# Attention product computed transposed and in split precision, with a ones column for the denominator

### Which function is being tuned?

```python
x = _layernorm(x + _L0_gnn_ref(x, adj, W_lang, W_grav, W_V, W_O, gate_logit, log_sigma))
x = _layernorm(x + _L1_gnn_ref(x, wq1, wk1, adj, bm1))
x = _layernorm(x + _L2_gnn_ref(x, wq2, wk2, adj, bm2))
x = _layernorm(x + _L3_gnn_ref(x, adj, adj, bias3))

# the first: two kernels K_l (cosine) and K_g (Gaussian), masked by adj, rows normalised
    K = w_l * K_l + (1.0 - w_l) * K_g
    return einsum('bne,fe->bnf', einsum('bnm,bmd->bnd', K, v), W_O)

# the second and third, the ones that the change acts on
def _L1_gnn_ref(x, wq, wk, wm, bm):
    q = jnp.einsum('c,bcn->bn', wq, x)
    k = jnp.einsum('c,bcn->bn', wk, x)
    scores = q[:, None, :] + k[:, :, None]
    scores = jnp.where(scores > 0, scores, NEG_SLOPE * scores)
    att = jax.nn.softmax(scores, axis=-1)
    agg = jnp.einsum('bcn,bmn->bcm', x, att)
    out = jnp.einsum('oc,bcm->bom', wm, agg) + bm[None, :, None]
    return jax.nn.relu(out)

# the fourth
    W = support * kernel
    out = jnp.einsum('bnf,nm->bmf', x, W) + bias
```

### Which lines change?

The attention product is turned round: the attention values are now the stationary operand, in tiles of 128 x 128, and `y_out` moves past them, so the result has the attention's columns on its partitions and 258 columns (256 and two more) in one bank. `y_out` gets a column of ones on either side (written once by GpSimd, ON), so the denominator comes out as one column of the same product. Attention values and Y are split into high and low parts (AH on ScalarE and AL on GpSimd; YA and YB now on VectorE too), and three products in fp32r take the place of one in fp32, the third with the attention's low part. VectorE takes the reciprocal of the denominator column (RC), ScalarE scales while it evicts (EV), and TensorE transposes the result back (UT) into the two Y banks, from which STA reads. DEN, DS and RES are gone. There are four sets of attention buffers instead of three, and the orders of all engines but SyncE's are new. The core of the diff, with the last lines of TensorE's old and new order:

```diff
 
 ORDERS = {
...
-    QT.0.1.0 DEN.1.0.1 U.1.0.1.1 QK.0.1.1 U.0.1.0.0 QT.0.1.1 DEN.0.1.0 U.0.1.0.1 YA.1.1.0 YB.1.1.0 YA.1.1.1 YB.1.1.1
-    QK.1.1.0 U.0.1.1.0 QT.1.1.0 DEN.0.1.1 U.0.1.1.1 QK.1.1.1 U.1.1.0.0 QT.1.1.1 DEN.1.1.0 U.1.1.0.1 L3.0.0 U.1.1.1.0
...
+    QK.0.1.1 AC.1.0.1.0 UT.1.0.0 AC.1.0.1.1 QT.0.1.1 L3.0.0 YA.1.1.0 AC.1.0.1.2 YB.1.1.0 AC.1.0.1.3 QK.1.1.0 UT.1.0.1
+    AC.0.1.1.0 QT.1.1.0 AC.0.1.1.1 YA.1.1.1 YB.1.1.1 AC.0.1.1.2 QK.1.1.1 AC.1.1.0.0 QT.1.1.1 AC.0.1.1.3 AC.1.1.0.1
+    UT.0.1.1 AC.1.1.0.2 AC.1.1.0.3 AC.1.1.1.0 UT.1.1.0 AC.1.1.1.1 L3.0.1 AC.1.1.1.2 AC.1.1.1.3 UT.1.1.1 L3.1.0 L3.1.1
...
 PAIRS = 2
+IN_PARTS = {(p, layer, h) for p in range(PAIRS) for layer in range(2) for h in range(2)}
...
-        if s == "L3" or s == "U" and a[2] == 1:
-            return kind == ("U" if first(pair) else "GP"[a[0] if s == "L3" else a[1]])
+        if s == "L3":
+            return kind == ("U" if first(pair) else "GP"[a[0]])
+        if s == "AC":
+            return kind == ("U" if first(pair) else "GP"[a[1]]) and a[2] % 2 == n
         if kind == "P":
...
         if kind == "Y":
-            return s in ("YA", "YB") or s == ("QK", "QT")[n] or s == "DEN" and n == 0 or early and a[0] == 2 + n
+            return s in ("YA", "YB", "UT") or s == ("QK", "QT")[n] or early and a[0] == 2 + n
         return s == "WO" and a[0] == 2 + n
...
-        y_out = [sb("y_out", [P, 2, KD, YW]), sb("y_out_late", [P, 2, KD, YW], over="wg_h")]
+        y_out = [sb("y_out", [P, 2, KD, YS], F32R), sb("y_out_late", [P, 2, KD, YS], F32R, over="wg_h")]
...
-        k_exp = [sb("k_exp", [P, D]), sb("k_exp_2", [P, D], over="z_l"), sb("k_exp_3", [P, D], over="kt_h")]
-        att = [sb("att", [P, KD, D]), sb("att_2", [P, KD, D], over="z_h"), sb("att_3", [P, KD, D], over="lang")]
-        den_sum = [sb("den_sum", [P, D]), sb("den_sum_2", [P, D], over="z_l", part=ROW), sb("den_sum_3", [P, D], over="kt_h", part=ROW)]
-        inv_den_bc = [sb("inv_den_bc", [P, D]), sb("inv_den_bc_2", [P, D], over="z_l", part=3 * ROW),
-                      sb("inv_den_bc_3", [P, D], over="kt_l", part=ROW)]
-        u = [sb("u", [P, NT, D]), xt_in, sb("u_3", [P, NT, D])]
+        k_exp = [sb("k_exp", [P, D]), sb("k_exp_1", [P, D]), sb("k_exp_2", [P, D], over="z_l"), sb("k_exp_3", [P, D], over="kt_h")]
+        att = [sb("att", [P, KD, D]), sb("att_1", [P, KD, D]), sb("att_2", [P, KD, D], over="z_h"), sb("att_3", [P, KD, D], over="lang")]
+        ut = [sb("ut", [P, KD, N]), sb("ut_1", [P, KD, N]), sb("ut_2", [P, KD, N], over="xt_in"), sb("ut_3", [P, KD, N])]
+        qk = sb("qk", [P, PAIRS, 2, KD, 2])
+        inv_den = sb("inv_den", [P, PAIRS, 2, KD])
 
 
         wo_h, wo_l = sb("wo_h", [P, KD, D], F32R, over="y_out"), sb("wo_l", [P, KD, D], F32R)
         wv0_h, wv0_l = sb("wv0_h", [P, KD, D], F32R), sb("wv0_l", [P, KD, D], F32R)
+
+        y_low = [sb("y_low", [P, 2, KD, YW], F32R, over="wo_l"), sb("y_low_late", [P, 2, KD, YW], F32R, over="wl_h")]
+        att_h = [sb("att_h", [P, KD, D], F32R, over="wo_l", part=4 * 2 * KD * YW), sb("att_h_1", [P, KD, D], F32R), sb("att_h_2", [P, KD, D], F32R, over="xt_h"),
+                 sb("att_h_3", [P, KD, D], F32R, over="xt_l")]
+        att_l = [sb("att_l", [P, KD, D], F32R, over="att"), sb("att_l_1", [P, KD, D], F32R, over="att_1"), sb("att_l_2", [P, KD, D], F32R, over="att_2"),
+                 sb("att_l_3", [P, KD, D], F32R, over="att_3")]
...
-        summed = Signal(sem("summed"), "POOL", ("DS",))
-        inverted = Signal(sem("inverted"), "ACT", ("DEN",))
+        att_hi = Signal(sem("att_hi"), "ACT", ("AH",))
+        att_lo = Signal(sem("att_lo"), "POOL", ("AL",), 2)
+        y_hi = Signal(sem("y_hi"), "ACT", ("YA", "YB"), 2, units=IN_PARTS)
+        den_known = Signal(sem("den_known"), "DVE", ("RC",))
+        one_set = Signal(sem("one_set"), "POOL", ("ON",))
         x_biased = Signal(sem("x_biased"), "ACT", ("XB",), 2)
         out_biased = Signal(sem("out_biased"), "POOL", ("LB",), 2)
...
-        def y_cols(layer, ot):
-
-            at = (2 if layer == 0 else 0) + ot * P
-            return slice(at, at + P)
+        def y_whole(pair):
+
+            return y_out[pair][:, :, :, 2:2 + YW]
+
+        def y_moved(layer):
+
+            return slice(4, 6 + N) if layer == 0 else slice(0, 2 + N)
+
+        def y_low_cols(layer):
+
+            return slice(2, 2 + N) if layer == 0 else slice(0, N)
+
+        def agg_cols(layer):
+
+            return slice(0, N) if layer == 0 else slice(2, 2 + N)
+
+        def den_col(layer):
+
+            return slice(N, N + 1) if layer == 0 else slice(0, 1)
 
         def q_at(layer):
...
+        def in_parts(pair, layer, h):
+
+            return (pair, layer, h) in IN_PARTS
+
+        def q_and_k(pair, layer, h):
+
+            if in_parts(pair, layer, h):
+                return qk[:, pair, h, :, :]
+            return f32(y_whole(pair)[:, h, :, q_at(layer):q_at(layer) + 2])
...
-            return 1 + h if pair else 0
+            return 2 * pair + h
...
-            def apply(pair, layer, h, c):
+            def accumulate(pair, layer, h, m):
                 n = att_set(pair, h)
-                for i in (2 * c, 2 * c + 1):
-                    pe.wait_ge(att_val.sem, att_val.after(pair, ("AV", layer, h, c), i % 2 + 1))
-                    for ot, b in enumerate(u_banks(pair, h)):
-                        if i == 0:
-                            take(b, pair, ("U", layer, h, 1))
-                        mm = pe.matmul(b.t[:], y_out[pair][:, h, i, y_cols(layer, ot)], att[n][:, i, :],
-                                       start=i == 0, stop=i == KD - 1)
-                        if i == KD - 1:
-                            mm.then_inc(b.full, 1)
-
-            def den(pair, layer, h):
-
-                take(yb[0], pair, ("DEN", layer, h))
-                pe.wait_ge(summed.sem, summed.after(pair, ("DS", layer, h)))
+                b = u_banks(pair, h)[m % 2]
+                take(b, pair, ("AC", layer, h, m))
+                if layer == 0:
+                    pe.wait_ge(one_set.sem, one_set.after(pair, ("ON", 0)))
+                c = slice(m * P, (m + 1) * P)
+                whole, part = b.t[:, 0:YW], b.t[:, agg_cols(layer)]
+                moved = [y_out[pair][:, h, i, y_moved(layer)] for i in range(KD)]
+                if not in_parts(pair, layer, h):
+                    for i in range(KD):
+                        pe.wait_ge(att_val.sem, att_val.after(pair, ("AV", layer, h, i // 2), i % 2 + 1))
+                        mm = pe.matmul(whole, att[n][:, i, c], f32(moved[i]), start=i == 0, stop=i == KD - 1)
+                else:
+                    for i in range(KD):
+                        pe.wait_ge(att_hi.sem, att_hi.after(pair, ("AH", layer, h, i // 2)))
+                        pe.matmul(whole, att_h[n][:, i, c], moved[i], start=i == 0, stop=False)
+                        pe.matmul(part, att_h[n][:, i, c], y_low[pair][:, h, i, y_low_cols(layer)], start=False, stop=False)
+                    for i in range(KD):
+                        pe.wait_ge(att_lo.sem, att_lo.after(pair, ("AL", layer, h, i // 2), i % 2 + 1))
+                        mm = pe.matmul(whole, att_l[n][:, i, c], moved[i], start=False, stop=i == KD - 1)
+                mm.then_inc(b.full, 1)
+
+            def turn(pair, layer, h):
                 n = att_set(pair, h)
-                pe.matmul(yb[0].t[:], f32(ones[:]), den_sum[n][:], start=True, stop=True).then_inc(yb[0].full, 1)
+                for ot, b in enumerate(yb):
+                    take(b, pair, ("UT", layer, h))
+                    for m in range(KD):
+                        if ot == 0:
+                            used = u_banks(pair, h)[m % 2]
+                            pe.wait_ge(used.free, used.read(pair, ("AC", layer, h, m)))
+                        mm = pe.transpose(b.t[:, m * P:(m + 1) * P], ut[n][:, m, ot * P:(ot + 1) * P], ident[:])
+                    mm.then_inc(b.full, 1)
...
                     if i == 0 and layer == 1:
-                        act.wait_ge(u_banks(pair, h)[1].full, u_banks(pair, h)[1].filled(pair, ("U", 0, h, 1)))
-                    nc.scalar.activation(y_out[pair][:, h, i, :], b.t[:, 0:YW], ACT.Copy).then_inc(b.free, 1)
+                        act.wait_ge(u_banks(pair, h)[1].full, u_banks(pair, h)[1].filled(pair, ("AC", 0, h, KD - 1)))
+                    to = y_whole(pair)[:, h, i, :]
+                    if in_parts(pair, layer, h):
+                        nc.scalar.activation(to, b.t[:, 0:YW], ACT.Copy).then_inc(y_hi.sem, 1)
+                    else:
+                        nc.scalar.activation(f32(to), b.t[:, 0:YW], ACT.Copy).then_inc(b.free, 1)
...
-            def den(pair, layer, h):
+            def att_high(pair, layer, h, c):
                 n = att_set(pair, h)
-                act.wait_ge(yb[0].full, yb[0].filled(pair, ("DEN", layer, h)))
+                act.wait_ge(att_val.sem, att_val.after(pair, ("AV", layer, h, c)))
```

(112 more changed lines are left out.)

47 lines of the change are left out of this document (20 added, 27 removed).

### What does the profiler show before the change?

One profiled execution on the slowest core, in us unless ns is written; L12 is line 12 of the kernel. 1 busy time (PEld: TensorE's weight loads), 2 busy tenths in 40 slices (PEclk: granted clock), 3 DMA queues, 4 the chain that ended last, 5 costly groups with the idle time before them and its releaser, 6 DMA issues.

```text
span 243.4 us, 3183 instructions; the slowest of 8 cores (240.1 to 243.4 us)
## 1 busy us (share of the span) xinstructions
PE 228.2 (94%) x1074; PEld 165.6 (68%) x1074; DVE 162.9 (67%) x402; ACT 111.3 (46%) x251; POOL 67.2 (28%) x52
## 2 busy tenths in 40 slices
PE   7879999999899999999999999999999999998950
PEld 6567889889899999988887485466545844443310
DVE  0139592630895855795857694669389859998992
ACT  2357642221644240737663644634745456417342
POOL 0428300001510000002372024607060606644430
PEclk9999999999999999999999999999999999999995
DMA  4999260000200000000060000000000000002038
GB/s 62 269 294 303 65 229 0 3 1 0 90 0 0 3 0 3 0 0 1 3 215 0 0 0 0 4 0 1 0 0 0 0 3 1 0 0 88 0 61 198
DMA packets 6607, 11.54 MB, mean 47 GB/s; under 512 B 1216, under 2 KB 1856, under 8 KB 6592
## 3 DMA queue, kind: packets, MB, share of 16 engines
q1 hardware_dynamic: 6592, 11.35, 16.3%
HBM read 9.25 MB, written 2.10 MB: 47 GB/s over the span
## 4 chain that ended last, share of the span: by engine, by line
PE 79%; DVE 9%; DMA 4%; SPq 2%; issue 2%; ACT 1%; ACTq 0%
PE bank_p L422 24%; PE bank_y L603 12%; PE bank_u L629 11%; PE bank_p L629 6%; PE bank_g L629 6%; PE bank_g L422 5%; DMA x<-in_w_v 4%; PE bank_y L639 3%; PE bank_g L429 2%; PE bank_g L430 2%; PE bank_u L422 2%; PE bank_y L542 2%; PE bank_u L647 1%; DVE x_late L1059 1%; PE bank_g L563 1%
## 5 line engine op out<-in xcount | busy, mean ns | idle before, releaser
L629 PE MATMUL bank_u<-att,y_out 128*128 128x512 f32 x64 | 28.8, 592 | 0.0
L1020 DVE TENSOR_SCALAR att<-k_exp,ab 128x512 f32<-128x512 f32 x32 | 23.2, 771 | 7.9 <-ACT k_exp L802 7.6
L1089 POOL TENSOR_TENSOR den_sum<-att 128x512 f32<-128x512 f32 x8 | 11.6, 1454 | 45.5 <-DVE att L1020 45.5
L629 PEld LDWEIGHTS bank_u<-att,y_out 128*128 128x128 f32 x64 | 11.8, 190 | 13.0 <-issue 12.7
L895 DVE SCALAR_TENSOR_TENSOR z_l<-z_h,bank_p 128x512 fp32r<-128x512 f32 x14 | 9.6, 685 | 15.5 <-ACT z_h L714 15.4
L714 ACT ACTIVATE z_h<-bank_p 128x512 fp32r<-128x512 f32 x14 | 8.3, 599 | 25.4 <-PE bank_p L422 20.1
L1111 POOL TENSOR_TENSOR xt_l<-xt_in,xt_h 128x512 fp32r<-128x512 f32 x6 | 8.2, 1370 | 41.2 <-ACT xt_h L695 41.0
L1102 POOL TENSOR_TENSOR v_l<-v_whole,v_h 128x512 fp32r<-128x512 f32 x4 | 5.2, 1310 | 51.2 <-ACT v_whole L718 51.2
L422 PE MATMUL bank_p<-xt_h,wg_h 128*128 128x256 f32 x64 | 18.0, 281 | 0.0
L422 PE MATMUL bank_p<-xt_h,wg_l 128*128 128x256 f32 x64 | 17.8, 279 | 0.0
L422 PE MATMUL bank_p<-xt_l,wg_h 128*128 128x256 f32 x64 | 17.8, 279 | 0.0
(11 more groups left out here) (194 smaller groups left out, 591.8 us busy)
## 6 DMA issues: line engine op xcount, KB each, us to landing
xt_in<-in_xt SPq DMA_DIRECT2D x6, 256.0 KB, 5.2
att<-in_w_l SPq DMA_DIRECT2D x4, 256.0 KB, 7.9
x<-in_w_o SPq DMA_DIRECT2D x4, 256.0 KB, 8.4
x<-in_w_v SPq DMA_DIRECT2D x4, 256.0 KB, 10.5
wg_stage<-in_w_g SPq DMA_DIRECT2D x4, 256.0 KB, 7.2
x<-in_xn SPq DMA_DIRECT2D x2, 512.0 KB, 4.5
x_late<-in_xn SPq DMA_DIRECT2D x2, 512.0 KB, 4.3
out<-x SPq DMA_DIRECT2D x4, 256.0 KB, 3.2
```

Source lines behind the costliest of these rows:

```text
L629: mm = pe.matmul(b.t[:], y_out[pair][:, h, i, y_cols(layer, ot)], att[n][:, i, :], start=i == 0, stop=i == KD - 1)
L1020: nc.vector.tensor_scalar(att[n][:, i, :], k_exp[n][:], ab[:, pair, h, 0, i:i + 1], ab[:, pair, h, 1, i:i + 1], mult, vmax).then_inc(att_v ...
L1089: pool_own.link(pool, nc.gpsimd.tensor_tensor(den_sum[n][:], att[n][:, 0, :], att[n][:, 1, :], ALU.add))
```

### How fast was the old version?

| | before |
|---|---|
| measured time, median of 3 (lowest, highest) | 246.23 us (245.88, 253.52) |
| the profiled execution's own time | 245.15 us |
| span of its slowest core | 243.4 us |
| TensorE busy | 228.2 us (94%) |
| TensorE weight loads busy | 165.6 us (68%) |
| VectorE busy | 162.9 us (67%) |
| ScalarE busy | 111.3 us (46%) |
| GpSimd busy | 67.2 us (28%) |
| TensorE in the chain that ended last | 79% |
| VectorE in that chain | 9% |

### Did it help?

The edit cost 1.2% of the run time.

The changed kernel takes 248.42 us (median of 6, 247.34 to 250.63), the kernel before 245.83 us beside it: a ratio of 1.0116, 95% interval 1.0077 to 1.0156. By that ratio it is slower by about 2.9 us, clear of the noise, and it lies above the range that was given. Of the changed kernel the slowest of the six executions is the one that was profiled: it took 250.63 us, with a span of 248.8 us on its slowest core.

What follows compares the result with a forecast made beforehand. TensorE's work was taken to bound the attention layers: 246.2 us, less 10.5 saved there, plus 4 of waits, less 1 in the tail, gives about 238.7 us, range 233.5 to 246.5.

Steps and rivals of the forecast that it cites:

- TensorE bounds the layers: Attention layers, about 20 to 220 us: TensorE hardly rests, so its reduction counts one for one until another engine or wait takes over.
- TensorE's saving, forecast at 10.5 us: Eight attention units: 7.76 us of old work each replaced by 6.45 us, saving 1.3 us a unit, 10.5 us in all.
- Waits taken at 4 us: Attention layers: 4 us taken back for Y banks held by two engines and the turning back, and attention passing three engines.
- strongest rival: Y banks, freed only after ScalarE then VectorE, stall TensorE 2 us a unit: about 251 us; slower by over 2% had 0.12.
- VectorE, forecast at plus 0.8 us a unit: Per attention unit, VectorE gains four low parts of Y and four reciprocals, about 2.1 us, and loses two 685 ns products.
- The forecast 80% of the attention layers: VectorE's load in the attention layers comes to about 80%, still fitting under TensorE.
- ScalarE's plus 2.5 us a unit: Per attention unit, ScalarE loses a logarithm and an exponential but copies attention high parts and four evictions: about plus 2.5 us.
- The tail, forecast 1 us shorter: Tail, bound by VectorE's chain: loses its separate scaling, one output product moves ahead of the last unit; about 1 us gained.

### Why was the prediction wrong?

**The main cause.** TensorE's products became 8.9 us shorter per core (226.3 to 217.4), and TensorE stood or restarted 13.6 us longer, counted by the distance between the starts of its products. Of that, 4.3 us lie between 60 and 82 us, where the new order draws the first unit's K and Y into the second pair's projections; 3.0 us are restarts of fp32r products behind fp32 ones; 5.4 us are further waits in the attention layers, about 3 of them owed to VectorE's making of the low part of Y; 0.9 us lie before 60 us. With that low part left out and TensorE's products kept, three kernels took 2.7, 3.4 and 3.0 us less than the same kernels with it. With the attention product in fp32 and nothing split, TensorE had 9.9 us more of products and the kernel took only 2.6 us more. That is where most of the expected gain went.

**TensorE bounds the layers: right before the change, and half right after.** The prediction let each microsecond of TensorE's work count in full, until a wait takes over. From 150 to 235 us it was busy for 80.2 to 83.2 of 85 us on the eight cores and is now for 78.7 to 79.6, with an excess of 9.8 us against 2.4, and the end of the attention unit's chain (the step that empties the Y banks, the normalising, the maximum of q) is what it waits for.

**TensorE's saving, forecast at 10.5 us: 8.8.** The old unit was priced at 7.76 us and measures 7.73, the 48 new products at 5.75 and measure 5.75. The eight transposes of the turning back were priced at 0.70 us a unit, and measure 0.87 at 0.109 each. What was missed is the restart, 0.19 us more for the first fp32r product behind one of 258 columns in fp32. It adds 3.0 us in all, which brings the net saving to 5.8. The trace of the kernel before shows such a step: at 85.35 us the first fp32r product behind four transposes lasts 0.36 us, where its neighbours last 0.28.

**Waits taken at 4 us: the step that failed.** All that TensorE would stand longer was one term of 4 us, an estimate without a row behind it, and it measures 13.6, the restarts included. The prediction gave it to the Y banks, held by two engines in turn and by the turning back, and to the attention's way through three engines; its strongest rival had the banks stall TensorE by 2 us in each unit, 16 in all. The waits in the attention layers grew by 5.4 us. The banks and VectorE's queue are in it with about 3; with nothing split the waits after 82 us were 3.2 us shorter, so the way through three engines has little part, and the 2.2 us that stay belong to the turning back and the new orders, which no run separates. The restarts and the first layer's new order had no term: that order was in the diff, was taken at nothing, and cost 4.3 us. With the old product and only the sequence of the first layer made new, TensorE's busy time from 60 to 82 us falls from 21.1 to 17.9 us, as in the changed kernel, so that loss is the order's and not the product's.

**That order could not simply be put back.** With the old order put back up to the second pair's projections the changed kernel took 1.0126 of the kernel before (1.0116 as it is); put back, and the two next waits filled with other work, 1.0158; put back until the first attention product, 1.0724. In the last, the hole at 60 us was gone and TensorE was busy for 23.8 of the 30 us from 120 to 150, where the changed kernel has 29.5 (and the kernel before 30.0). The old product with only the first layer's order new took 1.0573 and was busy for 25.4 us there. So a mixed order loses in this stretch with either product, and in both kernels all cores fell to half clock in it. That the early start of the first unit is the price of covering chains that have become longer fits these runs and is not shown by them; how much of the 4.3 us a better order could win was not found.

**VectorE, forecast at plus 0.8 us a unit, 6.4 in all: 2.2 us, for another reason.** Its total went from 162.9 to 165.1 us. The 32 attention multiplications fell from 771 to 541 ns each (7.3 us), which hides most of what was added. The forecast 80% of the attention layers is met (67.1 to 68.1 of 85 us from 150 to 235), but it was no rise: the kernel before had 69.1 to 70.4. ScalarE's plus 2.5 us a unit, 20 in all, measures 18.4 (111.3 to 129.7).

**The tail, forecast 1 us shorter: 0.6.** The time before TensorE's first start and after its last went from 10.9 to 10.3 us, and the first of the two stayed at 1.5.

**The clock.** On the three cores of the changed kernel that fell to half clock (1.2 GHz) for 3.4 us after the waits, the stretch from 60 to 82 us cost 7.0 to 7.3 us of excess against 5.2 to 5.6 on the other five. Since the slowest core counts, such a hole costs more than its waits. Besides, this profiled execution had a granted clock of 0.81 on all cores from about 16 us on, for 10.5 or 15.2 us. The changed kernel with the first layer's old order had 1.00 there on every core and about the same ratio, so it is not the cause of the loss; the excess before 60 us, where it falls, grew by 0.9 us. The Trainium skill, page "TensorE: Matmul & The Clock Gate", section "Seeing it yourself", tells of a third state beside the two, 13/16 of the clock, set by a current limit once three cores of a die run dense matmuls, and held while that load lasts. 0.81 agrees with that value; but here the full clock came back while TensorE was as busy as before, and no other profiled execution of this case shows the state. What set it, no run here shows.

### What carries over to other kernels?

When the bounding engine is full, price a cheaper form of its work by the whole unit: the restarts between kinds of product, the second engine that must empty a bank before it is free, and the order that must change to cover the longer chain. A saving of work there is an upper bound, to be compared with how long the stretches without filler become. Before counting new orders as neutral, look in the list for stages that lost what stood between them and their producer.

### What did the runs show of the hardware?

The 541 ns of an attention multiplication on VectorE, against 771 before, was not expected, since the instruction is the same. In the timeline of the kernel before, slowest core (VectorE, then GpSimd):

```profile
163.56 1.00 DVE L1020 TENSOR_SCALAR att<-k_exp,ab 128x512 f32<-128x512 f32 x2
164.93 1.50 DVE L1020 TENSOR_SCALAR att<-k_exp,ab 128x512 f32<-128x512 f32 x1
166.35 0.53 DVE L1020 TENSOR_SCALAR att<-k_exp,ab 128x512 f32<-128x512 f32 x1
...
164.64 1.50 POOL L1089 TENSOR_TENSOR den_sum<-att 128x512 f32<-128x512 f32 x1 [6.93 <-DVE att L1020]
```

The first two take 1.00 us together. The third starts 0.3 us behind GpSimd's sum and takes 1.50 us: it ends 0.3 us after that sum has ended (166.14). The fourth takes 0.53 us again. So the mean of 771 ns is made of two sorts: 24 of the 32 multiplications take 0.53 to 0.55 us, and 8 take 1.2 to 1.5. On each of the eight cores there are 8 of the long ones, and every one of these 64 began while a sum of GpSimd ran and ended 0.28 to 0.29 us after the sum did. After the change GpSimd's part waits for ScalarE's high part, and four in a row take 1.92 us:

```profile
174.80 1.92 DVE L1098 TENSOR_SCALAR att<-k_exp,ab 128x512 f32<-128x512 f32 x4 [0.90 <-ACT k_exp L867]
```

The Trainium skill, page "SBUF — State Buffer", section "SBUF: two separate sides", has VectorE and GpSimd share one pair of ports as an exclusive lock, for operations of VectorE in a two-port mode or with two inputs in SBUF, against one of GpSimd that reads SBUF: whichever of the two engines starts first holds it for its whole instruction, and the other is blocked. The trace agrees: a multiplication that came second ended 0.28 us after GpSimd's operation, however long that took, and one that came first kept its 0.54 us. After the change all 32 take 0.53 to 0.55 us.
